# A decoder layer on one core: expert placement, the order of the value products and of the long stage

**Profiler page.** The page is one execution under the profiler, slowest core; times in us unless marked ns, Lnnn a source line. Parts: engine busy times, 40 slices in busy tenths (PEclk is TensorE's granted clock), DMA queues, the critical chain, the costliest instruction groups (busy, mean ns, idle before and its releaser), DMA issues. The chain is left out here.

```text
span 1760.5 us, 23659 instructions
## 1 busy us (share of the span) xinstructions
PE 1321.9 (75%) x8861; PEld 585.5 (33%) x8861; DVE 1225.3 (70%) x2230; ACT 972.7 (55%) x1505; POOL 490.0 (28%) x574
## 2 busy tenths in 40 slices
PE   3275566667886988698868988798869882787878
PEld 1023223123223632354215522462235320116157
DVE  4284377957878788788779887977888782673133
ACT  0370660084677557764677467746776672472831
POOL 6143443151414231431324231414043101000000
PEclk9966566555996899689887999698969996698999
DMA  5101200220112001200120011101120001000000
GB/s 167 57 1 39 90 12 6 80 57 1 36 49 58 1 9 76 61 1 8 63 61 15 1 55 50 41 1 34 50 59 1 9 11 39 1 1 5 1 1 7
DMA packets 35410, 57.85 MB, mean 33 GB/s; under 512 B 2984, under 2 KB 27056, under 8 KB 33376
## 3 DMA queue, kind: packets, MB, share of 16 engines
q1 hardware_dynamic: 35296, 56.35, 9.9%
HBM read 42.78 MB, written 13.57 MB: 32 GB/s over the span
## 5 line engine op out<-in xcount | busy, mean ns | idle before, releaser
L752 ACT ACTIVATE PRB<-SS 128x512 f32<-128x512 f32 (+1 forms) x728 | 398.6, 596 | 218.2 <-PE SS L1146 217.7
L1588 DVE TENSOR_REDUCE PRB<-ZP 128x2 f32<-128x802 f32 x296 | 292.4, 988 | 100.9 <-PE ZP L1130 100.4
L1504 DVE SCALAR_TENSOR_TENSOR PRB<-PRB,SINKS 128x320 f32<-128x320 f32 x512 | 291.5, 636 | 86.0 <-ACT PRB L693 85.7
L1146 PE MATMUL SS<-QS,KS 64*128 64x512 bf16 x780 | 238.7, 403 | 91.5 <-ACT PRB L752 51.4
L550 POOL TENSOR_SCALAR_AFFINE_SELECT PRB<-PRB 64x512 f32<-64x512 f32 x256 | 188.7, 737 | 217.8 <-ACT PRB L678 202.3
L1588 DVE TENSOR_REDUCE PRB<-ZMA 128x2 f32<-128x802 f32 x216 | 213.4, 988 | 47.0 <-PE ZMA L1130 46.4
L1159 PE MATMUL ZMA<-PRB,V 128*9 128x512 f32 (+1 forms) x1664 | 230.9, 632 | 0.7 <-ACT PRB L744 0.6
L928 PE MATMUL ZP<-QS,KS 64*64 64x256 bf16 (+1 forms) x592 | 114.3, 378 | 69.7 <-ACT PRB L678 42.7
L678 ACT ACTIVATE PRB<-ZP 128x512 f32<-128x512 f32 x216 | 122.8, 607 | 67.0 <-PE ZP L928 66.1
L693 ACT ACTIVATE PRB<-PRB 128x1280 f32<-128x1280 f32 x128 | 154.3, 1260 | 3.3 <-POOL PRB L550 3.0
L1146 PEld LDWEIGHTS SS<-QS,KS 64*128 64x128 f16 x780 | 61.1, 96 | 266.3 <-ACT PRB L752 196.5
(11 more groups left out here) (240 smaller groups left out, 1836.3 us busy)
## 6 DMA issues: line engine op xcount, KB each, us to landing
QS<-q_scr SPq DMA_DIRECT2D x32, 384.0 KB
CIN<-in_ctx_t SPq DMA_DIRECT2D x8, 768.0 KB
q_scr<-PRB SPq DMA_DIRECT2D x8, 768.0 KB, 3.5
KS<-k_scr SPq DMA_DIRECT2D x16, 312.0 KB
k_scr<-KT SPq DMA_DIRECT2D x8, 416.0 KB, 2.5
KS<-k_scr SPq DMA_DIRECT2D x16, 208.0 KB
KS<-k_scr SPq DMA_DIRECT2D x32, 96.0 KB
KS<-k_scr SPq DMA_DIRECT2D x16, 104.0 KB
```

Of the source, the lines that this page charges most:

```text
L752: act.activation(PR2[0:n, u % 8, :], S[u % 2][0:n, :], ACT.Exp).then_inc(sem["sexp"], 1)
L1146: pe.matmul(bank[0:n, :], KS2[half(kv % 2), b % 2, kv // 2, n4 * P:n4 * P + n], QS2[half(kv % 2), b % 2, kv // 2, :, :].rearrange("p g t - ...
L1504: ins = dve.scalar_tensor_tensor(out=v, in0=v, scalar=SINKS[:, NH * br + h:NH * br + h + 1], in1=v, op0=ALU.is_ge, op1=ALU.mult)
L1588: dve.tensor_reduce(out=MPAIR.rearrange("p t (r x) c -> p t r x c", r=2)[:, t, :, 2 * n + g, c], in_=bank2[:, :, 0:MCOLS], axis=AX.X, op=A ...
```

**Timings so far.**

| | before |
|---|---|
| time, median of 3 | 1750.85 us (1750.68 to 1752.43) |
| profiled execution: its own time, its span | 1763.08 us, 1760.5 us |
| TensorE (PE) matmul busy, share of the span | 1321.9 us, 75% |
| VectorE (DVE) busy | 1225.3 us, 70% |
| ScalarE (ACT) busy | 972.7 us, 55% |
| GpSimd (POOL) busy | 490.0 us, 28% |
| granted TensorE clock, mean | 0.832 of full speed |

**Computes.**

```python
w = softplus(scores / sqrt(key_self));  w = where(causal, w, 0)
w = w * sigmoid(SCALE * w);  w = where(w < sinks, 0, w)
out = einsum('bhts,bhsd->bhtd', w / (w.sum(-1) + sinks + 1e-6), v) + probs_sink * v_null
x = layernorm(x + mean_over_branches(out @ W_O + bias))
x = layernorm(x + cross_attention(x, ctx_1024))          # softmax over 1601 rows, quantised projections
shared = (silu(x @ sg.T) * (x @ su.T)) @ sd.T
routed = sum over e of (silu(xe @ wg[e].T) * (xe @ wu[e].T)) @ wd[e].T   # xe: tokens whose top expert is e, scaled
x = layernorm(x + shared + routed)
```

**Change tried.** Expert 0 leaves the second head group. The third group holds experts 0 to 2 (before 1 to 3), the fourth 3 to 5 (before 4 to 6), the output chain 6 to 8 (before 7 and 8). The value products keep three steps, but these hold other units: first both halves of U0, head by head, and the lower half of U4; then U1, U2, U3; last the upper half of U4 alone. The lists `BETWEEN` and `C_AT` get another order; the numbers of "m" and "s" steps are given by the lists.

```diff
@@ -61,8 +61,8 @@
 QUERY_ROWS = ((slice(0, 3), 0), (slice(0, 1), 24), (slice(1, 3), 35))
 
 TAIL_STEPS, ROUTE_STEPS = 10, 6
-WINDOW = {0: {}, 1: {3: 0}, 2: {0: 1, 2: 2, 3: 3}, 3: {0: 4, 2: 5, 3: 6}}
-HIDDEN = {0: {}, 1: {2: 0}, 2: {0: 1, 1: 2, 2: 3}, 3: {0: 4, 1: 5, 2: 6}}
+WINDOW = {0: {}, 1: {}, 2: {0: 0, 2: 1, 3: 2}, 3: {0: 3, 2: 4, 3: 5}}
+HIDDEN = {0: {}, 1: {}, 2: {0: 0, 1: 1, 2: 2}, 3: {0: 3, 1: 4, 2: 5}}
 AHEAD = 3
 NAT_AT = {5: 0, 7: 1}
 QB = 64
@@ -72,11 +72,11 @@
 NX = KV * NT
 NPAIR = NH // 2 * TH * NC
 
-BETWEEN = ("m", "x0", "up7", "av0", "m", "h7", "av1", "x1", "m", "av2", "up8", "exp", "copy", "h8", "nat", "x1d", "norm", "down8", "x2", "m", "ctxT", "s", "ln3", "x2d", "m", "y1", "s", "x3", "s", "n1", "x3d", "m", "x4", "n2", "s", "m", "s", "s", "keys", "x4d", "s", "x5", "n3", "xb", "m", "p1", "s", "x5d", "n4", "m", "x6", "x6d", "s", "m", "x7", "x7d", "s", "m", "s", "p2", "out3")
+BETWEEN = ("x0", "m", "up6", "h6", "up7", "av0", "m", "h7", "av1", "av2", "x1", "copy", "m", "up8", "h8", "x1d", "nat", "down8", "norm", "x2", "x2d", "exp", "m", "ctxT", "x3", "s", "ln3", "m", "y1", "s", "x3d", "s", "n1", "m", "s", "n2", "s", "m", "x4", "keys", "s", "x4d", "x5", "n3", "s", "m", "p1", "s", "x5d", "xb", "out3", "m", "x6", "x6d", "s", "n4", "m", "x7", "x7d", "s", "m", "s", "p2")
 FIRST = ("x0", "av0", "x1", "av1", "x1d", "av2", "copy", "x2", "x2d", "x3", "x3d", "exp", "keys", "x4", "x4d", "nat", "x5", "x5d", "x6", "x6d", "x7", "x7d", "norm", "ctxT", "y1", "n1", "n2", "xb", "n3", "p1", "n4", "p2")
 S2_EARLY = 2 * BETWEEN.count("s")
 MX_EARLY = BETWEEN.count("m")
-C_AT = {MX_EARLY + k: c for k, c in ((7, 3), (10, 4), (13, 5), (16, 6), (19, 7), (22, 8), (28, 9), (32, 10))}
+C_AT = {MX_EARLY + k: c for k, c in ((7, 3), (10, 4), (13, 5), (16, 6), (19, 7), (22, 8), (28, 9), (33, 10))}
 SCALES_AT = {MX_EARLY + 3: 1, MX_EARLY + 5: 2}
 LAST_AT = {18: ("t5",), 20: ("t6", "t7"), 32: ("r0",), 34: ("r1", "r2")}
 LAST_PAIRS = {0: ("t0",), 2: ("t2",), 5: ("t4",), 14: ("t8",), 24: ("r3",), 26: ("r5",)}
@@ -100,7 +100,7 @@
     ksq_sb=1, knorm_ps=1, knorm_sb=1, kln=1, krs=1, kparts=1, kscr=16, kstack=4 * 16,
     qparts=1, qscr=16, qstack=4 * 16,
     z=NZ, zsp=NZ, masked=NH, top_masked=NH, gated=NH, thr=NH,
-    av1=4, av1_top=4, av1_sb=4, nat1=8, nat1_read=4, ctxT_ps=2, ctxT_sb=2, y1=1,
+    av1=4, av1_low=4, av1_sb=4, nat1=8, nat1_read=4, ctxT_ps=2, ctxT_sb=2, y1=1,
     ln1_var=1, ln1_rstd=1, x1=1,
     csq=2, cn_half=1, cn_ms=1, cn_r=1, yq=1, yT_ps=2, yT_sb=2, kvn=4, kvn_read=4, khl=1, kT_ps=2, kT_sb=2,
     k2scr=16, k2stack=6 * 16,
@@ -763,7 +763,7 @@
                 for n, step in enumerate(BETWEEN if i else FIRST):
                     if step == "x0" and i + 1 < B:
                         rotate_inputs(i + 1, 0)
-                    elif step in ("up7", "up8") and i >= 3:
+                    elif step in ("up6", "up7", "up8") and i >= 3:
                         gate(i - 3, int(step[-1]))
                     elif step == "ctxT":
                         context_heads(i)
@@ -963,7 +963,8 @@
                         up_product(b - 3, experts[0])
                         ahead(g, 1)
                         ahead(g, 2)
-                        down(b - 3, experts[0] - 1)
+                        if experts[0]:
+                            down(b - 3, experts[0] - 1)
                         gate_product(b - 3, experts[1])
                         values(b, g - 1, 0)
                         values(b, g - 1, 1)
@@ -983,8 +984,6 @@
                             route(b - 3, 2)
                         if b >= 3 and g == 1:
                             spread_inputs(b - 3)
-                            gate_product(b - 3, 0)
-                            up_product(b - 3, 0)
                         if g:
                             for j in range(3):
                                 values(b, g - 1, j)
@@ -1002,13 +1001,23 @@
                     if g == 0 and b >= 3:
                         pe.wait_ge(sem["o2_sb"], at("o2_sb", b - 3, 2))
                 if j == 2:
-                    pe.wait_ge(sem["av1_top"], at("av1_top", b, g + 1))
-                for part in ((("U0", 0, 0), ("U4", 0, 1)), (("U1", None, 0), ("U2", None, 0), ("U3", None, 0)),
-                             (("U4", 1, 1), ("U0", 1, 2)))[j]:
-                    for h in range(4 * g, 4 * g + 4):
-                        last = block_values(h, *part)
-                if j != 1:
-                    last.then_inc(sem[("av1_top", None, "av1")[j]], 1)
+                    pe.wait_ge(sem["av1_low"], at("av1_low", b, g + 1))
+                heads = range(4 * g, 4 * g + 4)
+                if j == 0:
+                    for h in heads:
+                        block_values(h, "U0", 0, 0)
+                        block_values(h, "U0", 1, 2)
+                    for h in heads:
+                        last = block_values(h, "U4", 1, 1)
+                    last.then_inc(sem["av1_low"], 1)
+                elif j == 1:
+                    for unit in ("U1", "U2", "U3"):
+                        for h in heads:
+                            block_values(h, unit, None, 0)
+                else:
+                    for h in heads:
+                        last = block_values(h, "U4", 0, 1)
+                    last.then_inc(sem["av1"], 1)
 
             def block_values(h, unit, r, v):
 
@@ -1018,8 +1027,8 @@
                 dst = (M, ACC)[block // 2][c:c + DH + 1, :].rearrange("p (b q t) -> p q b t", b=BR, q=2)[:, block % 2]
                 return pe.matmul(dst, V1[rows, v, h, :],
                                  PRB[rows, h % 8, col:col + 256].rearrange("p (b t) -> p b t", b=BR),
-                                 start=(unit, r) in (("U0", 0), ("U4", 0), ("U1", None), ("U3", None)),
-                                 stop=block < 2 or unit in ("U2", "U0"), skip_group_check=True)
+                                 start=unit in ("U0", "U1"), stop=block < 2 or (unit, r) in (("U3", None), ("U4", 0)),
+                                 skip_group_check=True)
 
             def rows_of_heads(b, g, t):
                 pe.wait_ge(sem["av1_sb"], at("av1_sb", b, g + 1))
@@ -1205,7 +1214,7 @@
                     elif step[0] == "x" and step[1:] in "01234567":
                         if i + 1 < B:
                             rotate_inputs(i + 1, int(step[1:]))
-                    elif step in ("up7", "up8"):
+                    elif step in ("up6", "up7", "up8"):
                         if i >= 3:
                             gate_up(i - 3, int(step[-1]))
                     elif step == "down8":
@@ -1705,7 +1714,7 @@
                             maxima(i - 1, pair_of(n))
                     elif step == "copy":
                         copies(i, NH // 4 - 1)
-                    elif step in ("h7", "h8"):
+                    elif step in ("h6", "h7", "h8"):
                         if i >= 3:
                             hidden(i - 3, int(step[-1]))
                     elif step == "norm":
```

**Predicted.** VectorE was taken to bound the second head group, TensorE the third and the output chain. Gains of 0.6 us in five rounds and about 0.5 in three sum to 4.5 us (0.26%): 1746.5 us, range 1737 to 1756.

**Outcome.** Change in run time: +0.33%.

The changed kernel took 1753.73 us, the median of 20 executions (1750.59 to 1758.40), against 1750.64 us for the kernel before in 20 (1738.28 to 1756.59). The ratio is 1.0033 with a 95% interval of 1.0017 to 1.0050: slower by 0.33%, where 0.26% faster was forecast. (The quotient of the two medians alone is 1.0018, that of the two means 1.0031.)

What follows compares the result with a forecast made beforehand.

Steps and rivals of the forecast that it cites:

- The step that failed and decided the outcome: Long stage: the new order should close some waits, 0.8 us of the roughly 3 us of small gaps there.
- The second step that failed: Second to fourth head groups: moving experts and pairing value products gives 2.4 us, of which 2.0 is counted.
- The work moved: Output chain: one more expert costs 2.7 us, less 0.5 for its own value products, 2.2 us.
- The value products in pairs of row halves: U0's 16 matmuls, alternating between row halves, were to take half the time, 0.5 us saved per group.
- ScalarE's earlier start in the third group: Third head group: ScalarE waits 3.45 us for the third gate product; a 1.16 us down product ahead goes away.
- The rounds without experts: Three rounds without experts: a gain of about 0.5 us in each.
- 0.6 us gain: Rounds with experts: net gain of 0.6 us in each of five, 3 us.
- The other side that the prediction named: Value halves don't overlap, order closes no wait: 2.7 us cost against 1.5 won, five times, 1757 us; chance of slower 0.21.

**Why the prediction was wrong.**

The main cause: the new order of the output chain's list, its second half above all. In the rounds with experts it closes no wait at full clock, and with it TensorE's granted clock is lower. The change took 0.9984 of the time before (0.9953 to 1.0015) with the old order left in place, and 1.0033 (1.0017 to 1.0050) with the new one; the new order alone made the kernel before 0.54% slower. Over the timed executions the mean granted clock was 0.833 to 0.836 of full speed in the three kernels with the new second half of the list and no added work (the change, the order alone, the change with only that half new), and 0.839 to 0.841 in the five without it. Two kernels show that the clock takes time from the change, both of them the changed kernel with useless matmuls added: with expert 0's gate and up products done once more in the second head group it took 0.9958 of the time before at a clock of 0.844, and with four products of 128 by 128 in a 0.69 us gap of the output chain 0.9981 at 0.842. So more work on the busiest engine made the changed kernel 0.75 and 0.52 points faster.

- The step that failed and decided the outcome: that the new order would close 0.8 us of waits per round. With experts it closes none. At full clock the long stage, where they were to close, takes 68.55 us before and 68.61 after, and the later half of the output chain (from the copies of the context to the last copies of the queries) 22.20 and 22.15 us. In place of the gain, three of the four rounds 3 to 6, those with experts and a next batch, have half clock in that later half: 23.34 us at a mean clock of 0.93, where the kernel before has 22.2 us at 1.00 in all eight rounds seen. The fall follows a wait of 0.69 us for ScalarE that the new order puts behind the output product (the longest wait of this part in the old order is 0.59 us in these rounds, further on). The second half of the list costs the more (1.0070 with only that half new, 1.0020 with only the first).
- The second step that failed: that the attention would win 2.0 us for the move, with durations read at one clock. It won 1.1 us: 0.7 from the second group's gate functions to the fourth's (40.4 us on the mean of ten rounds in two profiles, 39.7 after) and 0.4 behind that. Both kernels have half clock in the third head group: a gate product takes 2.08 us after and 2.07 before in the round shown, and 1.13 only in the second profile. But it lasts longer after. A stretch at a mean clock c is at half clock for 2(1 - c) of its length, which makes 13.8 us before (clock 0.83), 18.6 us after (0.77) and 14.2 us with expert 0's products done twice (0.82). The gate and up products that left the second head group had made one dense run on TensorE with the value products behind them; without them the engine waits 2.90 us for VectorE's copy soon after the value products, where it waited 0.32 us before. In four traces of kernels with these products at their old place the clock of the stretch was 0.77 to 0.93, and 0.93 in five of 20 rounds; in six traces of kernels without them there it was 0.75 to 0.83 in all 30. From the kernel before's rows 0.06 of the clock is worth some 2 us here ((43.0 - 37.2) / (0.93 - 0.77) per unit), so by this estimate 0.7 us was left of a gain of about 3 us at the same clock. This loss alone does not make the change slower: the kernel with the old order has it too, with clocks of 0.75 to 0.80, and took 0.9984.
- The work moved was sized right. The early output chain, from the transposes of the next inputs to the copies of the context, was to lose 2.2 us net to the third expert; it lost 2.63 us in every round (14.86 to 17.49 us). Of this 0.41 us is only a pair of maxima that the new order puts behind the start of the stretch, and the stretch ahead is 0.37 us shorter for it. Done alone, the move costs 2.62 us, and the value steps save 0.41 us: 2.2 us.
- The value products in pairs of row halves overlap as forecast. All 56 instructions take 3.03 us where they took 3.44 us, 0.4 us less (0.5 forecast); the value steps done alone brought the kernel to 0.9970 (0.9936 to 1.0003, which includes 1). The Trainium skill, in "TensorE: Matmul & The Clock Gate", Part 3, states that matmuls whose tiles lie in different rows of the array run at the same time; the trace agrees, with 2.49 us for 48 instructions, 16 of them paired, where those that are not paired took 66 ns each.
- ScalarE's earlier start in the third group was worth nothing, and the sum counted nothing for it: it begins three to four microseconds sooner and then waits 3.14 us for scores behind VectorE's copy.
- The rounds without experts gained more than forecast: the first three rounds together 6.2 us in the traces (504.2 to 498.0 us), where 1.5 was forecast. The value steps alone gave 2.4 us there and the new order alone 2.0, for which the sum had no term of its own; that is luck, and it covers what the attention missed in the five other rounds. Rounds 3 to 6 took 748.3 us after and 744.6 before, a loss of 0.9 us each where 0.6 us gain was forecast; but this mean of two profiles is of 753.1 and 736.1 us. By the stretches, an estimate, each round with experts loses 2.2 us in the output chain and (rounds 3 to 6) 0.9 on the mean in its later half, and wins 1.1 in the attention; less the 6.2 us this makes some 3 us for the kernel, where the medians differ by 3.1.
- The other side that the prediction named, row halves that don't overlap and an order that closes no wait, was half right: the halves do overlap, the order closes nothing in the rounds with experts, and that it lowers the clock was not named.

What stays open is how the order lowers the clock. The wait of 0.69 us is not enough for it: it stands in all 16 rounds seen of four kernels, and half clock follows in 5. The kernel with only the second half of the order new shows no half clock in the later half of the output chain, but 0.64 us more there, and a lower clock (0.93) in two of four long stages behind it. The added products in the second head group also removed the half clock 60 us later; they also move the value products 3.3 us later in the round, and no kernel with such a delay and no products was run, so added work and shifted work are not told apart. Nor do the parts add up: alone they make -0.30, +0.49 and +0.54 points, together +0.33.

The Trainium skill, in "TensorE: Matmul & The Clock Gate", section "HAM oscillation — how this bites in real kernels", states that idle gaps between bursts of matmuls can make the gate drop the clock again and again within one kernel. The traces agree that the clock falls again and again, but behind smaller gaps: in the Trainium skill's example each wait is longer than the burst ahead of it, and here waits of 2.90 us and of 0.69 us stand between longer stretches of work.

**What to carry to other kernels.**

On TensorE, work that looks free because another engine is the limit can shorten the time at half clock behind it; before moving it away, look at the granted clock of the stretch behind it, and price that stretch at both levels. Put a new order of work into a kernel by itself: here it was the part that made a kernel slower that was otherwise level with the old one. Where a kernel's executions differ by half a per cent, read the same stretch in several rounds with the clock beside it, and test a suspected fall by adding useless matmuls in the gap. A shorter time then shows that the clock was worth something; which place it came from has to be read over many rounds.

**What was not expected of the hardware.**

The same instructions in the same order had granted clocks between 0.77 and 0.93 in one stretch of different rounds (43.0 and 37.2 us), and whole executions of the kernel before lay between 1734.84 and 1761.01 us; over these 83 executions the time falls as the mean granted clock rises (correlation -0.74). The same wait of 0.69 us at the same place was followed by half clock in 5 of 16 rounds and by full clock in the others. And eight more matmul instructions, in either of two places, made the kernel no slower: both kernels were faster than the one without them.
